# Layer 0 of a two-layer convolution block: the x_dbl copies, the fold and the first softplus group of each chunk put in other places

### What is the reference?

```python
x = hs @ in_proj_w.T                       # B=2, 64x64 tokens, DI=1536
xs = conv3x3_depthwise(x) + conv_b
xs = xs * sigmoid(xs)
x_dbl = xs_seq @ x_proj_w.T                # 48 + 4 + 4 rows
dt, Bs, Cs = split(x_dbl, [R, R + DSTATE])
delta = softplus(einsum('blr,dr->bdl', dt, dt_w[0]) + dt_b)
dA = exp(delta[..., None] * A)
dBu = (delta * u)[..., None] * Bs
states = scan(a*s + b) over tokens
y = sum_n(states * Cs) + D_param * u
y = layer_norm(y) * ln_g + ln_b
out = y @ out_proj_w.T
```

### Which lines change?

The group of four at the chunk's fourth slot becomes a pair there and a pair two slots later; the other two groups stay groups of four. On TensorE the fold moves from before the fourth matmul group of the projection to before the second, and the delta pair from before the fifth to before the fourth. On ScalarE the first x_dbl copy moves behind both products and the skip copy, and the second behind decays 2 and 3. In the fourth slot the new tile's evacuation comes after the softplus pair and its table load.

```diff
-        def group_at(S):
-            q, r = divmod(S - S_SP, NSP)
-            return q if r == 0 and 0 <= q < NT // NSP else None
+        PAIRS = {0: (0,), 2: (2,), 4: (4, 6), 8: (8, 10)}
+
+        def pairs_at(S):
+            c, r = divmod(S - S_SP, K)
+            return [c * K + j for j in PAIRS[r]] if r in PAIRS and 0 <= c < NCH else []
...
-                        if t == 3 and fold_of is not None:
+                        if t == 1 and fold_of is not None:
                             fold_xproj(fold_of)
-                        if t == 4 and pair_of is not None:
+                        if t == 3 and pair_of is not None:
                             delta_pair(pair_of, S)
...
                     if new is not None and S % K:
-                        in_proj(new, to_fold if within else None, NSP * group if inside else None, S)
-                    if group is not None:
-                        delta_pair(NSP * group + (2 if inside else 0), S)
+                        in_proj(new, to_fold if within else None, pairs[0] if inside else None, S)
+                    if pairs and not inside:
+                        delta_pair(pairs[0], S)
...
-                    if group is not None and not inside:
-                        delta_pair(NSP * group + 2, S)
+                    if len(pairs) > 1:
+                        delta_pair(pairs[1], S)
...
-                    c = chunk_at(S, S_XP[2] + 1)
-                    if c is not None:
-                        act.wait_ge(s_xp, 2 * (c + 1))
-                        wait(act, s_bw, 16 * c)
-                        nc.scalar.activation(XD[:], p_dt[:, 0, :], ACT.Copy).then_inc(s_xe, 1)
                     if b is not None:
                         product(b, 0)
...
                     c = chunk_at(S, S_XP[2] + 1)
                     if c is not None:
-                        act.wait_ge(s_xf, c + 1)
-                        nc.scalar.activation(XD[:], p_dt[:, 1, :], ACT.Copy).then_inc(s_xd, 1)
+                        act.wait_ge(s_xp, 2 * (c + 1))
+                        wait(act, s_bw, 16 * c)
+                        nc.scalar.activation(XD[:], p_dt[:, 0, :], ACT.Copy).then_inc(s_xe, 1)
                     if i is not None:
                         keep_state(i, 0)
                         act.wait_ge(s_scp, 2 * i + 1)
                         decay(i, 2)
                         decay(i, 3)
+                    c = chunk_at(S, S_XP[2] + 1)
+                    if c is not None:
+                        act.wait_ge(s_xf, c + 1)
+                        nc.scalar.activation(XD[:], p_dt[:, 1, :], ACT.Copy).then_inc(s_xd, 1)
...
-                    q = group_at(S)
-                    if new is not None and S % K and q is None and S % 4 != 2:
+                    pairs = pairs_at(S)
+                    if new is not None and S % K and S % 4 in (0, 1):
                         evacuate(new)
...
-                    q = group_at(S)
-                    if q is not None:
+                    if pairs:
                         nc.scalar.preload_act_table_set(SPSET)
-                        softplus(NSP * q)
-                        softplus(NSP * q + 1)
-                        if new is not None:
+                        softplus(pairs[0])
+                        softplus(pairs[0] + 1)
+                    if len(pairs) > 1:
+                        if new is not None and S % K:
                             evacuate(new)
-                        softplus(NSP * q + 2)
-                        softplus(NSP * q + 3)
+                        softplus(pairs[1])
+                        softplus(pairs[1] + 1)
+                    if pairs:
                         nc.scalar.preload_act_table_set(EXPSET)
+                    if new is not None and S % 4 == 3 and len(pairs) < 2:
+                        evacuate(new)
```

More of the change, by code:

```diff
@@ L627, in _ @@
                         norm1_tensor(0, 0, 0)
-                    group = group_at(S)
+                    pairs = pairs_at(S)
                     new = tile(S, 0)
@@ L631, in _ @@
                     within = new is not None and (new // K) % CPB > 0
-                    inside = within and to_fold is not None and group is not None
+                    inside = within and to_fold is not None
                     if to_fold is not None and not within:
```

### What did one profiled run look like?

The page is one execution under the profiler, slowest core; times in us unless marked ns, Lnnn a source line. Parts: engine busy times, 40 slices in busy tenths (PEclk is TensorE's granted clock), DMA queues, the critical chain, the costliest instruction groups (busy, mean ns, idle before and its releaser), DMA issues. The chain is left out here.

```text
span 3682.1 us, 39373 instructions
## 1 busy us (share of the span) xinstructions
PE 3382.5 (92%) x10888; PEld 1745.1 (47%) x10888; DVE 2868.8 (78%) x4117; ACT 2345.9 (64%) x4095; POOL 2346.0 (64%) x1557
## 2 busy tenths in 40 slices
PE   5875799999999999999999999998798999999999
PEld 4432234333343344334333343343346877767787
DVE  4469999999999988999999999998754345565532
ACT  1357787887878867877788777887535555443211
POOL 0139898999989978898998989999830001112211
PEclk7897799999999999999999999999899999999999
DMA  7244355555556545555555555555533223356654
GB/s 288 81 144 118 92 137 150 153 148 147 139 149 159 145 130 131 149 142 146 158 144 150 134 147 160 136 160 146 139 87 114 66 83 107 117 191 210 209 199 153
DMA packets 217179, 529.93 MB, mean 144 GB/s; under 512 B 24744, under 2 KB 45928, under 8 KB 214016
## 3 DMA queue, kind: packets, MB, share of 16 engines
q1 hardware_dynamic: 173952, 376.39, 32.5%
q0 software_dynamic: 43008, 151.02, 18.5%
HBM read 346.17 MB, written 80.48 MB: 116 GB/s over the span
## 5 line engine op out<-in xcount | busy, mean ns | idle before, releaser
L575 PE MATMUL p_in<-xn,win_v 128*128 128x512 f32 (+1 forms) x2304 | 1064.3, 611 | 125.4 <-ACT halo L766 83.0
L591 PE MATMUL p_op<-uy,wout_ring 128*128 128x512 f32 x2160 | 987.5, 606 | 39.0 <-DVE x_res L970 38.9
L935 DVE TENSOR_TENSOR_SCAN p_da<-p_da,state,g_ring 128x512 f32<-128x512 f32 x672 | 827.3, 1277 | 107.9 <-ACT p_da L725 70.3
L907 POOL TENSOR_TENSOR g_ring<-du,B_bc 128x2048 f32<-128x2048 f32 x192 | 870.7, 4535 | 16.7 <-DMA B_bc<-bc_scratch 1.8
L956 DVE SCALAR_TENSOR_TENSOR p_cv<-win_v,conv_w,p_cv 128x512 f32<-128x512 f32 x960 | 722.8, 753 | 87.9 <-ACT p_cv L787 67.0
L575 PEld LDWEIGHTS p_in<-xn,win_v 128*128 128x128 f32 x2304 | 440.8, 197 | 705.8 <-issue 705.8
L591 PEld LDWEIGHTS p_op<-uy,wout_ring 128*128 128x128 f32 x2160 | 401.1, 192 | 614.2 <-issue 539.9
L725 ACT ACTIVATE p_da<-delta,A 128x512 f32<-128x512 f32 x768 | 499.4, 682 | 12.5 <-ACT state L730 0.2
L941 DVE TENSOR_TENSOR g_ring<-p_da,C_bc 128x512 f32<-128x512 f32 x768 | 486.9, 675 | 0.0
L1387 PE MATMUL banks<-x_split,w_split 128*128 128x512 f32 x1152 | 458.9, 398 | 11.0 <-DVE x_split L1590 5.5
L1389 PE MATMUL banks<-x_split,w_split 128*128 128x512 f32 x1152 | 450.4, 391 | 0.0
(11 more groups left out here) (220 smaller groups left out, 4070.3 us busy)
## 6 DMA issues: line engine op xcount, KB each, us to landing
g_ring<-g_ring POOLq DMA_DIRECT2D x192, 512.0 KB, 5.6
win_v<-in_win SPq DMA_DIRECT2D x192, 384.0 KB, 3.1
wout_ring<-wout_scratch SPq DMA_DIRECT2D x184, 384.0 KB, 3.8
x_ring<-x_scratch SPq DMA_DIRECT2D x192, 256.0 KB, 2.7
q_scratch<-q_ring POOLq DMA_DIRECT2D x96, 256.0 KB, 2.5
x_split<-q_scratch SPq DMA_DIRECT2D x96, 256.0 KB, 3.4
out<-x_ring POOLq DMA_DIRECT2D x96, 256.0 KB, 3.0
x_res<-in_x SPq DMA_DIRECT2D x90, 256.0 KB, 4.5
```

Source lines behind the costliest of these rows:

```text
L575: last = nc.tensor.matmul(p_in[:, 0:n], WR[:, i % NW, t, :], XN[:, t, off:off + n], start=(t == 0), stop=(t == XT - 1))
L591: last = nc.tensor.matmul(p_op[:], OR[:, e % NO, k - h * HALF, :], ucol(c * K + k), start=(k == 0), stop=(k == K - 1))
L907: nc.gpsimd.tensor_tensor(G[:, i % NG], DU[:].unsqueeze(1).broadcast_to([P, NS, N]), BB[:], ALU.mult).then_inc(s_dbu, 1)
L935: nc.vector.tensor_tensor_scan(bank, bank, G[:, i % NG, n, :], init, ALU.mult, ALU.add)\
```

### How long did it take before?

| | |
|---|---|
| median of 3 runs | 3685.06 us (3684.29 to 3686.72) |
| profiled execution | 3683.9 us, span 3682.1 us, mean granted TensorE clock 0.967 |
| TensorE (PE) busy | 3382.5 us, 92% |
| VectorE (DVE) busy | 2868.8 us, 78% |
| ScalarE (ACT) busy | 2345.9 us, 64% |
| GpSimd (POOL) busy | 2346.0 us, 64% |

### Did it help?

Change in run time: -0.28%.

| | before | after |
|---|---|---|
| median of 14 runs | 3684.76 us (3682.61 to 3687.75) | 3675.34 us (3667.56 to 3678.84) |
| ratio after to before | | 0.9972, 95% interval 0.9965 to 0.9980 |
| profiled execution | 3683.9 us, span 3682.1 us | 3673.7 us, span 3671.9 us |

A forecast was written before the change was run, and what follows sets the result against it. The prediction took VectorE as tightest, TensorE nearly as full. Of at most 4.6 us a chunk removed, it kept about 1.5 us after new waits two slots on; 16 x 1.5 = 24 us, so 3661 us, range 3622 to 3690 us.

The forecast's parts named there:

- VectorE is the tightest engine in the body of layer 0.: Layer 0 body: VectorE waits for little but ScalarE's decays, 62.2 us in 1,700 us; TensorE is nearly as full.
- The 2.46 us wait ahead of the second scans goes, most of the 2.13 us goes, and TensorE's 0.88 us go.: Chunk's fourth slot: decays between copies and half the softplus leaving remove at most 4.6 us a chunk, 73 us over 16.
- The pair that lands two slots on makes VectorE wait 2 to 3 us again.: Two slots after the fourth: 3.8 us of new ScalarE work; VectorE, now early, waits for next decays some 2 to 3 us.
- About 1.5 us a chunk is kept.: Per chunk: of at most 4.6 us removed, about 1.5 us stays after VectorE's renewed waits; TensorE's own gain about 0.88 us.
- Times 16 chunks, 24 us.: Whole kernel: 1.5 us kept in each of 16 chunks gives 24 us, so 3661 us.
- On the other side, ScalarE is loaded in three slots running and cannot catch up, 3706 us.: Sixth to eighth slots: late evacuations hold TensorE, 1.3 us a chunk lost, 3706 us; slower by over 0.2% given 0.15.

### Why was the prediction right about the slot and wrong about the size?

Some words first. Layer 0 runs in 16 chunks, numbered from 0, of 12 slots; the fold is the matmul of TensorE that adds the two halves of x_dbl in a chunk's fourth slot, and it needs the first x_dbl copy of ScalarE. Chunks 3 to 6 and 11 to 14 are steady, all about equally long. Chunk times are from one profiled execution of each kernel.

The main cause of the measured outcome, 9.4 us gained where 24 were forecast, is this. The change is two changes. Splitting the first group of four softplus gains 21 us: made alone, it took 3663.84 us, ratio 0.9942, with 1.65 us kept in each steady chunk and 2.3 and 0.9 us in chunks 1 and 2. The new order of the x_dbl copies and the fold gives 11.5 of them back: made alone, it took 3694.35 us, ratio 1.0030, slower than before. What the order costs hangs on one operation, the first x_dbl copy, which now stands behind three other operations of ScalarE, in three of the chunks: with that copy ahead of them again in chunks 1, 2 and 8 (and behind the last) and all else as in the change, the kernel took 3660.66 us, 14.7 us less than the change's 3675.34. Some 6 of the 14.7 us are seen as shorter chunks 1 and 2 (3.9 us) and a shorter wait in chunk 8 (1.84 us). The rest is within what TensorE's lower granted clock can cost, as told below.

Step by step:

- **"VectorE is the tightest engine in the body of layer 0."** Wrong. In 770 us of steady chunks VectorE was busy 734.0 us and TensorE 742.2, too near to tell by waits alone. With one convolution tap left out, 9 us less for VectorE in each chunk, a steady chunk fell from 153.7 to 151.2 us, not by 9, and TensorE's busy time in it was 148.0 and 147.5 us. And with the sixth slot's softplus pair put behind the decays VectorE's 2.05 us wait there went, yet the chunk was 0.6 us longer than with the change. TensorE bounds these chunks. The rule of the Trainium skill, "Perfetto Trace Analysis", section "Optimization Strategy", is to look for the gaps on the engine that one optimizes for and what ends them. The trace agrees when the engine is TensorE: its gaps were 5.65 us a chunk, and 1.54 of the 1.84 us gained there are gaps that went.
- **"The 2.46 us wait ahead of the second scans goes, most of the 2.13 us goes, and TensorE's 0.88 us go."** Right: none, 0.81 us and none were left, and the fourth slot of a steady chunk got 3.9 us shorter.
- **"The pair that lands two slots on makes VectorE wait 2 to 3 us again."** Right in what the trace shows: 3.8 us of new ScalarE work behind TensorE's projection, a wait of 2.05 us, that slot 2.3 us longer. But taking this wait away did not shorten the chunk (the kernel with the sixth slot's pair behind the decays), which speaks against it as the cause of the 2.3 us. TensorE now does there the pair of delta matmuls, 1.13 us, that it no longer does in the fourth; that VectorE's wait only follows TensorE's pace is argued from this and not shown by itself.
- **"About 1.5 us a chunk is kept."** Nearly right, for a steady chunk: 1.84 us, as the change has it in chunks 3 to 6 and 11 to 14, but for a half-clock stretch of before in chunk 12. That is partly luck: the 1.5 us were worked out from what VectorE keeps of its waits, with 0.88 us as TensorE's own gain, and 1.54 of the 1.84 us turned out to be TensorE's gaps.
- **"Times 16 chunks, 24 us."** This is the step that failed: the factor 16, and with it the late first copy, which the sum put at nothing. The count was of all chunks, and the fourth slot read was one of the steady ones. In the profiled executions chunks 3 to 6 and 9 to 14 together gave 19.3 us, 1.7 of them that half-clock stretch of before. Chunks 1 and 2 gave nothing (149.6 and 152.0 us against 149.6 and 151.6), and chunks 7 and 8 took 8.3 us back (161.9 and 173.2 against 159.8 and 167.0). In the fourth slots of chunks 1 and 2 no output projection runs, so TensorE reaches the fold early and waits for the copy, 1.22 and 2.43 us, where it did not wait before. In chunk 8, the start of the second image, the fold stands ahead of the whole projection, and its wait grew from 2.17 to 4.01 us. With the copy early in chunk 8 (and behind the last chunk) alone the kernel took 3670.05 us, 5 us less than the change. Chunk 7's 2.1 us are not such a wait: the same instructions took 161.9 us at a granted clock of 0.97 in the change and 159.1 us at 0.99 in the kernel with the copy early in chunks 1, 2 and 8. The prediction read the copy's delay of some three ScalarE operations nowhere as a price.
- **"On the other side, ScalarE is loaded in three slots running and cannot catch up, 3706 us."** It did not happen in a steady chunk: the three slots after the sixth are together 0.2 us shorter than before.

Much of the loss goes with the clock. From 1250 to 1420 us the granted clock was 1.00 before and 0.94 after. One of the half-clock stretches (1.2 instead of 2.4 GHz) begins within TensorE's 4.01 us of idle time, and the projection behind it took 7.01 instead of 5.31 us. Over the 15 us from the start of the fold's wait in chunk 8 the granted clock was 0.77 in all three profiled executions with a wait of 4.01 us; in the five with a wait of 2.17 us it was 0.89 in three and 1.00 in two. Over whole executions it was 0.9644 on average in the change (14 runs, 0.963 to 0.966) and 0.9668 with the copy early in chunks 1, 2 and 8 (6 runs, 0.966 to 0.968), against 0.967 before and 0.968 with the split alone. As an estimate, the difference of 0.0024 over the 3672 us costs 9 us at most, and less where TensorE is idle at half clock; with the 6 us seen in the chunks that covers the 14.7 us.

What stays open is how the late copy lowers the clock. The longer wait in chunk 8 goes with a lower clock in every execution, but other half-clock stretches, in chunk 7 among them, stand where the kernels run the same instructions, and no run shows what decides them.

### What carries over to other kernels?

Read a pipeline's price for each kind of chunk before multiplying: the filling ones, the steady ones and those at a boundary have other engines in front, and an operation that is late without harm in one is waited for in another. Where two engines are both 95% busy, take a piece of work off one and see whether the chunk gets shorter; removing 2.05 us of the other engine's waits bought nothing here. And where a change has two parts, time each alone: here one part was worth more than twice the whole. Compare the granted clock of all the runs too: a difference of 0.0024 is up to 9 us of this kernel.

### What was unexpected of the hardware?

The two table loads around a softplus pair cost what the rows say and no more: in a steady sixth slot of the change the load took 1.28 us and the next operation began 1.29 us after its start (1678.75 to 1680.04, and 1681.33 to 1682.62). The Trainium skill, "ScalarE: Activation LUTs", section "What ACT_TABLE_LOAD costs", has 1.283 us for the load, which agrees, and another 1.38 us of drain for a switch to a different set, of which these rows show nothing.

Around the start of the second image the granted clock fell to half in seven of the eight profiled executions, all but that of the kernel before, and in differing places, also behind waits of 2.17 us. With the split alone the projection behind such a wait took 7.01 us, in the kernel before 5.31 us behind the same 2.17 us. The Trainium skill, "TensorE: Matmul & The Clock Gate", section "What's actually happening", has it that activity releases a clock that is otherwise halved. The half clock that begins within 4.01 us of idle time agrees with it; the runs here don't tell what decides it at 2.17 us.
